# Expert rows in units of 128: from 35 blocks of one expert to 30 steps of two units with an expert each

**Profile.** One profiled execution on the slowest core, in us unless ns is written; L12 is line 12 of the kernel. 1 busy time (PEld: TensorE's weight loads), 2 busy tenths in 40 slices (PEclk: granted clock), 3 DMA queues, 4 the chain that ended last, 5 costly groups with the idle time before them and its releaser, 6 DMA issues.

```text
span 841.3 us, 20947 instructions
## 1 busy us (share of the span) xinstructions
PE 695.0 (83%) x6530; PEld 589.0 (70%) x6531; DVE 532.5 (63%) x1085; ACT 313.9 (37%) x704; POOL 422.6 (50%) x302
## 2 busy tenths in 40 slices
PE   1416799999999998659999974179999999999964
PEld 1315687789889997238888863159999999989822
DVE  6895899745555555169899889835555555555505
ACT  3886677433333332022232221243333333333300
POOL 0003488888888885111100100137888888888520
PEclk9757999999999999769999995579999999999977
DMA  9987543656555654710000003043444444444473
GB/s 304 376 312 235 153 70 63 145 99 112 94 112 94 113 94 63 219 50 2 1 0 0 2 1 101 6 133 57 75 75 75 75 75 75 75 75 75 56 211 114
DMA packets 76803, 85.51 MB, mean 102 GB/s; under 512 B 7008, under 2 KB 68448, under 8 KB 76384
## 3 DMA queue, kind: packets, MB, share of 16 engines
q0 software_dynamic: 26880, 36.72, 26.8%
q1 hardware_dynamic: 49888, 48.35, 17.7%
HBM read 50.97 MB, written 34.08 MB: 101 GB/s over the span
## 4 chain that ended last, share of the span: by engine, by line
PE 61%; DVE 11%; issue 10%; DMA 8%; POOL 5%; SPq 3%; ACT 1%; DVEq 0%; ACTq 0%; POOLq 0%
PE PS L796 57%; POOL expert_sums L528 3%; PE PS L853 3%; DMA expert_sums<-zeros 3%; DMA A<-xn_rows,token 2%; DVE A L1335 2%; POOL A L509 2%; DMA W<-w 1%; SPq L432 1%; DMA A<-expert_sums 1%; DVE A L1332 1%; DMA expert_sums<-A,place 1%; DVE A L1539 1%; ACT A L630 1%; DVE A L1246 1%
## 5 line engine op out<-in xcount | busy, mean ns | idle before, releaser
L796 PE MATMUL PS<-A,W 128*128 128x256 f16 (+1 forms) x2356 | 279.1, 277 | 4.0 <-issue 2.2
L796 PE MATMUL PS<-W,A 128*128 (+1 forms) x2228 | 275.2, 280 | 5.6 <-issue 2.4
L509 POOL DMA_INDIRECT A<-xn_rows,token x140 | 177.7, 1270 | 192.7 <-DVE token L1358 123.9
L528 POOL DMA_INDIRECT expert_sums<-A,place x140 | 231.7, 1655 | 64.5 <-issue 40.4
L796 PEld LDWEIGHTS PS<-A,W 128*128 (+1 forms) x2356 | 238.5, 110 | 32.7 <-issue 6.4
L796 PEld LDWEIGHTS PS<-W,A 128*128 128x128 f16 (+1 forms) x2228 | 225.7, 103 | 37.0 <-issue 8.6
L706 ACT ACTIVATE A<-PS,b1s 128x256 f32<-128x256 f32 x340 | 131.5, 478 | 179.2 <-PE PS L796 179.2
L1392 DVE CAST A<-A 128x1280 f16<-128x1280 f32 x68 | 56.5, 831 | 198.0 <-ACT A L706 197.9
L1394 DVE TENSOR_TENSOR A<-A 128x1280 f16<-128x1280 f32 x68 | 101.5, 1493 | 2.3
L796 PE MATMUL PS<-A 32*128 32x128 f32 (+3 forms) x1248 | 66.7, 283 | 31.9 <-DVE A L1335 23.3
L699 ACT ACTIVATE A<-PS 128x512 f16<-128x512 f32 x70 | 41.9, 599 | 114.4 <-PE PS L853 114.3
(11 more groups left out here) (162 smaller groups left out, 430.9 us busy)
## 6 DMA issues: line engine op xcount, KB each, us to landing
W<-w SPq DMA_DIRECT2D x24, 640.0 KB, 11.1
A<-expert_sums SPq DMA_DIRECT2D x16, 512.0 KB, 6.2
expert_sums<-zeros SPq DMA_DIRECT2D x2, 2304.0 KB, 19.0
expert_sums<-zeros SPq DMA_DIRECT2D x12, 384.0 KB, 2.7
xn_rows<-A SPq DMA_DIRECT2D x8, 512.0 KB, 7.1
A<-b SPq DMA_DIRECT2D x2, 1536.0 KB, 8.4
A<-xn_rows,token POOLq DMA_INDIRECT x140
expert_sums<-A,place POOLq DMA_INDIRECT x140
```

Source lines behind the costliest of these rows:

```text
L509: nc.gpsimd.indirect_dma_start(XG[q][:, u * D:(u + 1) * D], None, xn_dram[:, :], bass.IndirectOffsetOnAxis(ap=token[:, at:at + 1], axis=0) ...
L528: nc.gpsimd.indirect_dma_start(sums_dram[f][q][:, :], bass.IndirectOffsetOnAxis(ap=place[:, at:at + 1], axis=0), YO[q][:, u * D:(u + 1) * ...
L796: return nc.tensor.matmul(out_, l, r, start=start, stop=stop_, skip_group_check=True)
```

**Timings so far.**

- three timed runs: 838.91, 842.14, 844.80 us; median 842.14
- the profiled execution: 843.17 us, span 841.3 us, mean granted clock 0.914
- TensorE (PE) busy: 695.0 us, 83% of the span, 6530 matmuls
- VectorE busy: 532.5 us, 63%
- GpSimd (POOL) busy: 422.6 us, 50%
- ScalarE busy: 313.9 us, 37%

**Task.**

```python
x = x + 0.5 * ffn(layernorm(x))
x = x + attention(layernorm(x))        # lightning attention, 16 heads, chunks of 128
x = x + 0.5 * ffn(layernorm(x))        # the same weights again
```

```python
probs = softmax(x @ Wr + br); top_vals, top_idx = top_k(probs, 3); ew = softmax(top_vals)
for e in range(12):
    sel = top_idx == e
    w_e = sum(where(sel, ew, 0)) / max(sel.sum(), 1)      # one weight per expert, a mean
    h = relu(x @ w1[e] + b1[e])                            # 256 -> 640
    h = h @ w2[e] + b2[e]                                  # 640 -> 256
    out += mask_e * (w_e * h)
phi = sigmoid(relu(out.mean(1) @ Wp1 + bp1) @ Wp2 + bp2)   # one gate per batch entry
out *= 1 - 0.8 * (phi > 0.7)
```

**Modification.** A step still handles two units of 128 rows, but each unit now has an expert of its own. Experts are padded to multiples of 128 rows, 59 units (`NT`) hold all pairs, and 30 steps (`NB`) run them, the last with one unit. In `first` each unit has its own weight tiles, so it is 60 matmuls of 128 columns per step, with 60 weight loads; `second` stays at 30 matmuls of 256 columns. `relu` makes 10 activations of 128x128. PE takes weight tiles through byte views of W1 and W2, and lowers a unit's 20 or 10 addresses together, ahead of its matmuls. The experts are read by one call per step and engine, without the bounds check. Both units' scatters now go to different lanes (unit u to lane u), and each waits for its own lane's scatter of the step before. In the first call two experts are prepared per step over four steps (`RAMP`), two before the first block. The tail handles 128 rows in place of 256.

```diff
-NB = 35
-NT = NB * W
+NT = (T * P * K - E) // P + E
+NB = (NT + 1) // W
...
+        def experts(engine, b):
+            _, values = nc.values_load_multi_w_load_instructions(
+                eou[0:1, bass.ds(b * W, units(b))], engines=[engine], min_val=0, max_val=E - 1,
+                skip_runtime_bounds_check_because=...)
+            return values
...
             def scatter(f, b):
-                if b >= 2:
-                    pool.wait_ge(y_sent[q], landed(f, b))
-                    pool.sem_inc(pool_held, 1)
...
+                for u in range(units(b)):
+                    if b >= 1:
+                        pool.wait_ge(y_sent[u], 16 * (SCATTERS[u] * f + b))
+                        pool.sem_inc(pool_held, 1)
                     at = b * W + u
                     nc.gpsimd.indirect_dma_start(
-                        sums_dram[f][q][:, :],
+                        sums_dram[f][u][:, :],
...
                 def relu(b, q):
-                    e = act.value_load(eob[0:1, bass.ds(b, 1)], min_val=0, max_val=E - 1)
+                    es = experts(mybir.EngineType.Activation, b)
...
-                    for c in range(IC):
-                        ins = nc.scalar.activation(HF[q][:, c * W * P:(c + 1) * W * P], hidden(q, c), ...
+                    for u in range(W):
+                        for c in range(IC):
+                            ins = relu_chunk(u, c, es[u], q)
...
+                    for b in range(RAMP):
+                        if b:
+                            high(b + 2, b % 2)
+                        if b == 1:
+                            act.wait_ge(scaled, 2)
+                        high_parts(2 * b + 4)
+                        high_parts(2 * b + 5)
...
+                        weighted_b2(2 * b + 2)
+                        weighted_b2(2 * b + 3)
...
+                        relu(b + 1, 1 - b % 2)
...
+                def first_weights(e):
+                    tiles = [[[w1_bytes[:, bass.ds(e * (4 * SLOT) + 2 * (part * SLOT + k * I + c * P), 2 * P)]
+                               .bitcast(F16) for part in range(2)] for k in range(KC)] for c in range(IC)]
+                    for c in range(IC):
+                        for k in range(KC):
+                            for part in range(2):
+                                pe.lower_ap(tiles[c][k][part], for_matmul_weights=True)
+                    return tiles
...
+                def first(b, q, prepared=None):
+                    es = experts(mybir.EngineType.PE, b)
+                    tiles = first_weights(es[0])
                     if prepared is not None:
                         pe.wait_ge(w_lo, prepared)
                     pe.wait_ge(xl_ready, FREE + f * NB + b + 1)
                     pe.wait_ge(relu_done, f * NB + b + 1)
-                    for c in range(IC):
-                        dst = hidden(q, c)
-                        n = 0
-                        for k in range(KC):
-                            for part, src in ((0, XH), (0, XL), (1, XH)):
-                                w = w1h[:, bass.ds(e * (2 * SLOT) + (part * SLOT + k * I + c * P), P)]
-                                ins = matmul(dst, w, src[q][:, k, :], n == 0, n == 5)
...
+                    for u in range(W):
+                        if u:
+                            tiles = first_weights(es[u])
+                        for c in range(IC):
+                            ins = first_chunk(q, c, u, tiles)
+                    ins.then_inc(layer1, 1)
...
                 def second(b, q):
-                    e = pe.value_load(eob[0:1, bass.ds(b, 1)], min_val=0, max_val=E - 1)
+                    es = experts(mybir.EngineType.PE, b)
+                    tiles = second_weights(es[0])
                     pe.wait_ge(hl_ready, FREE + f * NB + b + 1)
                     pe.wait_ge(y_ready, f * NB + b + 2)
+                    for u in range(W):
+                        if u:
+                            tiles = second_weights(es[u])
...
-                    with pe.Fori(1, PREP) as j:
-                        for u in range(2):
-                            transposes(j * 2 + (u + 2), u)
-                            first(j * 2 + (u + 1), 1 - u, j * 8 + (4 * u + 12))
-                            second(j * 2 + u, u)
...
-                first(NB - 1, 0, tail=True)
-                second(NB - 2, 1)
+                first_tail()
+                second(LAST - 1, 0)
                 second_tail()
...
                 if f == 0:
                     low_parts(0)
+                    low_parts(1)
...
-                with dve.Fori(first_plain, (NB - 3) // 2) as j:
+                with dve.Fori((RAMP // 2, 1)[f], (NB - 4) // 2) as j:
```

More of the change, by code:

```diff
@@ L34 @@
 W = 2
[L35 to L37 removed]
+NT = (T * P * K - E) // P + E
+NB = (NT + 1) // W
+assert NT % W == 1 and NB % 2 == 0
 ASSIGN = T * K
@@ L403, in build, with units @@
         calls = (0, 1)
+        def units(b):
+            return NT - W * LAST if isinstance(b, int) and b == LAST else W
+        def experts(engine, b):
+            _, values = nc.values_load_multi_w_load_instructions(
+                eou[0:1, bass.ds(b * W, units(b))], engines=[engine], min_val=0, max_val=E - 1,
+                skip_runtime_bounds_check_because="a count of ones, and the instruction that writes it takes the "
+                                                  "smaller of it and E - 1")
+            return values
         def bcast_row(ap, n):
@@ L773, in blocks @@
                         relu(j * 2 + q, q)
+                high(LAST, 1)
+                relu(LAST - 1, 0)
                 relu_tail()
@@ L850, in transposes @@
                     pe.wait_ge(xl_ready, f * NB + b + 2)
-                    for u in range(W):
+                    for u in range(units(b)):
                         for k in range(KC):
@@ L883, in second, with first_tail @@
+                def first_tail():
+                    tiles = first_weights(experts(mybir.EngineType.PE, LAST)[0])
+                    pe.wait_ge(xl_ready, FREE + f * NB + LAST + 1)
+                    pe.wait_ge(relu_done, f * NB + LAST + 1)
+                    for start, stop_ in TAIL:
+                        for c in range(start, stop_):
+                            ins = first_chunk(1, c, 0, tiles)
+                        ins.then_inc(tail_first, 1)
                 def second(b, q):
-                    e = pe.value_load(eob[0:1, bass.ds(b, 1)], min_val=0, max_val=E - 1)
+                    es = experts(mybir.EngineType.PE, b)
+                    tiles = second_weights(es[0])
@@ L885, in second @@
                     pe.wait_ge(hl_ready, FREE + f * NB + b + 1)
                     pe.wait_ge(y_ready, f * NB + b + 2)
+                    for u in range(W):
+                        if u:
+                            tiles = second_weights(es[u])
+                        n = 0
+                        for c in range(IC):
+                            for part, src in ((0, HH), (0, HL), (1, HH)):
+                                ins = matmul(bank[7][:, u * D:(u + 1) * D],
+                                             src[q][:, (c * W + u) * P:(c * W + u + 1) * P], tiles[c][part],
+                                             n == 0, n == 14)
+                                n += 1
@@ L919, in blocks @@
                 transposes(1, 1)
-                first_plain = 0
                 if f == 0:
-                    first(0, 0, 8)
-                    for b in range(2):
-                        transposes(b + 2, b)
-                        first(b + 1, 1 - b, 4 * b + 12)
+                    first(0, 0, 4 + 4 * W)
+                    for b in range(RAMP):
+                        q = b % 2
+                        transposes(b + 2, q)
+                        first(b + 1, 1 - q, 4 + 4 * W * (b + 2))
                         if b == 0:
```

281 lines of the change are left out of this document (132 added, 149 removed).

**Outcome.** Run time went down by 5.7%.

The changed kernel takes 794.87 us (median of four runs, 794.72 to 798.21) against 842.62 us for the kernel before in the same comparison: a ratio of 0.943, 95% interval 0.941 to 0.946. 48 us are gained where 32 were forecast. The profiled execution took 794.92 us with a span of 793.1 us.

A forecast was written before the change was run, and what follows sets the result against it. PE was taken to bound the blocks. Gains of 12 us in the first call and 20 us in the second sum to 32 us off the profiled 843.2 us: 811 us, range 780 to 850 us (0.81).

The forecast's parts named there:

- the rival of 783 us: PE's sequencer keeps up, through larger packs or a deeper lead: step 7.06 us, 28 us more gain; chance 0.18.
- start of the second call: ScalarE's ten activations cost 0.7 us once at the second call's start, where `second(0)` already waits.
- Fewer steps: 30 steps for 35, the last half empty: 38 us less per call, 77 us in all, before what is given back.
- the 56 ns: Each 128-column matmul in `first`, with its weight load, takes 56 ns: `first` 3.36 us for 3.27.
- The Trainium skill's 81 ns: Rival: a load and short matmul pair in `first` costs 81 ns, step 8.56 us, 858 us in all; chance 0.10.
- The 70-column rows: Profile rows of the table product: 12 matmuls of 70 columns, each with its own load, 55 to 59 ns apart.
- The sequencer: PE's reads and addresses ahead of `second`, 1.4 us against 0.95 us of cover, add 0.56 us: step 7.62 us.
- Ahead of `first`: At the loop's edge, 2.3 us of sequencer work against 1.85 + 0.44 us of cover: just covered.
- The unpacked addresses: Rival: PE's weight addresses come one to an instruction, 10.0 us a step, 930 us in all; chance 0.09.
- The ramp: First call's start, bound by VectorE's 39.6 us of expert preparation: `second(4)` can start at about 135 us.
- ScalarE: Ten activations take 2.6 us for 1.94; the 0.7 us fits the slack of 1.5 us: nothing in the steady part.
- The tail: Second call's end takes 7.4 us with its start; the last unit's scatter queues behind two others, 1.9 us a call.

The follow-up runs named there:

- The constants: Changed kernel with PE taking experts 0 and 1 as constants, so it reads no expert and computes no weight address while running: 784.0 us, ratio 0.928.
- the float16 views: Changed kernel with addresses still computed together per unit, but on float16 views in place of byte views: 845.1 us (one run).
- The experiment with copies: Changed kernel with VectorE making the weights' low parts by copying the high ones in place of multiply and subtract: 788.4 us (one run).
- The reordering: Changed kernel with GpSimd issuing lane 1's scatter ahead of lane 0's in a call's last three steps: 792.64 us, ratio 0.940.

**Why the prediction was right, and where its sizes were off.**

The forecast was 811 us, faster, in a range of 780 to 850; 794.9 lies in it, midway between the forecast and the rival of 783 us in which the sequencer keeps up. From the traces:

| term | forecast | measured |
|---|---|---|
| first call, last matmul earlier by | 14.7 us | 21.4 us |
| its scatters at the end | -1.9 | -4.3 (12.2 for 7.9 us from last matmul to sums) |
| between the calls | 0 | -1.1 |
| start of the second call | -0.7 | +1.5 |
| 27 steps and tail of the second call | 22.7 | 34.1 |
| its scatters at the end | -1.9 | -3.1 (10.7 for 7.6) |
| behind the last sums | 0 | -0.1 |
| sum | 32 | 48 |

The forecasts in this table add to 32.9; the prediction rounded the first call's 14.7 - 1.9 = 12.8 down to 12. Two more slips of its working, 39.6 us for 12 x 4 x 0.82 = 39.4 and 0.56 for 0.45 + 0.1, change nothing.

- *Fewer steps* and *the 56 ns* were right. The Trainium skill's 81 ns for such a pair (TensorE: Matmul & The Clock Gate, Back-to-back issue gap) does not hold here: 60 pairs start in 3.35 us, and by 81 ns they would need 4.86. The 70-column rows had been the right neighbour.
- *The sequencer* is the term that was mis-sized: 0.56 us a step forecast, 0.12 measured in the second call and 0.27 in the first, which makes 27 x 0.44 + 23 x 0.29 = 18.6 us, more than the whole difference of 16. The lead of 17 matmuls held. What failed is the sum ahead of `second`, 1.4 us: the two experts come in one read of 0.55 us, not in two reads with an address each (0.82), and ten addresses take 0.27 us, not 0.38. What is left equals the cover. The constants show that without reads and addresses no cost is left, and the float16 views (+0.38 us of packs ahead of `second`, 0.8 us more ahead of each unit's `first`) show what a step pays as soon as the work exceeds the cover.
- *Ahead of `first`* the prediction had about nothing to pay, and 2.1 us a call were paid, but its two sides were both wrong. It set 2.3 us of work, the loop's edge included, against 2.3 us of cover. In the trace the edge is over before the gathered rows land; behind that landing stand 1.4 us of read and packs against 1.5 us of cover. That the two errors nearly cancelled is luck. GpSimd was costed only for whether PE's matmuls wait for it, which they do not; that PE's sequencer does was overlooked.
- *The unpacked addresses* were a real rival: 919.8 us for the 930 priced. That an instruction takes 0.13 us with its neighbours, read from one `first` of the kernel before, carried over (10.0 us a step were priced, 9.4 and 10.0 measured).
- *The ramp* was right: `second(4)` at 134.9 us for 135, VectorE's low parts from 63.0 to 127.3 us, PE waiting 12 us for them. The experiment with copies shows the cause.
- *ScalarE* hid its work as costed, and so did *GpSimd's* scatters.
- *The tail* was costed by the wrong lane. The prediction let the last unit's scatter queue behind two others, in lane 0. What the sums wait for is lane 1, whose last scatter had started ahead of the last matmul before and now waits on step 28. The reordering moved it as the chain says. In it stands a delay that no run explained: GpSimd starts scatter (27,0) 2.1 us behind the end of VectorE's weighing (309.25 to 311.36, most of it the 1.81 us of issue in the chain above), where the same step took 0.8 us in the kernel before.
- *The start of the second call* came out 2.2 us better than forecast; no run took it apart.

**What to carry to other kernels.**

Before splitting matmuls into shorter ones, count what the engine's sequencer does between them: the cover is matmuls issued ahead times their duration, so it halves with them, and address work that cost nothing at 109 ns a matmul cost 125 us at 56. Look also for a wait on data in the sequencer's own order: whatever stands behind it is covered only from the arrival of the data on. Read run-time values for several steps in one instruction ahead of such a wait, and compute addresses from them in groups, in the unit that needs no scaling. At the end of a pipeline, ask which queue or table the next stage takes first, and let that one's work be issued first.

**What the runs showed of the hardware.**

- A read of run-time values into PE's sequencer took 0.30 us for one value, 0.55 for two and 0.82 for six starting at unit 4j. Four values took 0.33 to 0.6 us when they started at unit 4j, and 1.0 to 1.3 us when they started at 4j + 2; the cause is open.
- Reads of two values took up to 1.2 us in the first call while SyncE's clears ran, and at most 0.87 us there without them.
- Instructions of PE's sequencer come further apart than they hold it: plain ones of 32 ns 0.112 us, those of 46 ns 0.124 us (both between matmuls), packed ones of up to 74 ns, one behind the other, 0.133 us. Four packed ones made 20 addresses, so it is mostly their number that counts.
- PE's sequencer ran 17 pairs of load and matmul ahead, at 256 columns as at 128. When it stood at a wait for an indirect gather, its next instruction started 0.03 us behind the last landing.
